# A graph network of seven layers: the 8-head layer as a 4-stage pipeline with its scores inside the head columns, and the 4-head layers' destination scores held on chip

## The chip, the core and the metric

The program runs on one core of a Trainium2 chip. Times are microseconds (us) on the device for one execution of the whole kernel. The core's engines run side by side and wait for each other by semaphores: TensorE (PE, matrix products; PEld is its weight load), VectorE (DVE), ScalarE (ACT), GpSimd (POOL), and SyncE (SP), which here issues DMAs only.

## The reference

x has 3125 nodes of 256 numbers. There are 53125 edges, sorted by destination. Seven layers follow each other: one attention layer with 8 heads and edge attributes, three averaging layers, one normalized sum, two attention layers with 4 heads; after some of them come a residual and a layer norm. The 8-head layer, with `seg` a sum or a maximum over the edges of one destination:

```
h = x @ W.T                                   # 8 heads of 32
enc = relu(edge_attr @ edge_W.T + edge_b)     # per edge, 8 heads of 32
alpha = leaky(h[src].a_src + h[dst].a_dst + (enc * h[dst]).sum(-1))
ex = exp(alpha - segmax(alpha)[dst])
out = segsum(h[src] * ex / segsum(ex)[dst])
```

The 4-head layers have alpha = leaky(el[src] + er[dst]), without the edge term, and a residual and an ELU behind. The sum layers add x[src] over the edges of a destination.

## The kernel before

Edges are cut into 416 tiles of 128, a tile's edges on the 128 partitions, and 8 tiles (T) make a group: 52 groups (NG) a layer. Node values stand transposed in `acc`, features on partitions. For each layer a node stage (`node_pe`, `node_act`, `node_dve`) builds a table in HBM, one row of 256 features and some scores per node, and the edge stage then goes through the groups.

GpSimd runs all gathers: one indirect DMA a tile brings the 128 source rows (L1377, `rows<-table,src_idx`). In the 8-head layer, layer 0, a second one brings the 128 destination rows (L1367, `drows<-table,dst_idx`), since the edge term needs h[dst]. They stand in one queue, in the program's order: eight of L1367, eight of L1377, for each group. Two buffers of source rows serve layer 0 and four the others (ROW_BUFS); a gather into a buffer waits for `rows_free`.

Layer 0's edge stage is `edge_pe`, `edge_act`, `edge_dve`. TensorE makes enc from the attributes (L470, `encode`, f32 with 4 rows); VectorE multiplies it with h[dst] and reduces by head (`score_half`, L919 and L924), then adds the scores that stand in the gathered rows. The maximum over a destination's edges is found by turning the scores (L482), two scans along the edges (L964, L965), a carry from tile to tile on one partition (L975, L976), and a second turn with the carries in it (L492, L495). ScalarE takes the exponent into PSUM (`ex_ps`), VectorE multiplies it into the source rows (`messages`, L905, eight a group), and TensorE sums by a one-hot of the destinations (L404, L408). One group's chain is run through before the next one's scores, except for `encode` and half of `score_half`.

The 4-head layers (`gat_pe`, `gat_act`, `gat_dve`) are a pipeline already: while group g is summed, group g+1 has its scores and group g+2 its destinations. There the destination scores come by a product: a tile's edges go to at most 128 neighbouring nodes, and `turned_hots` (L1012) compares `high_row`, the edges' place among these on every partition, with the partition's number. The result times the scores of those nodes (`near`, three bf16 parts, L541) gives er[dst]. SP loads both, with the penalties `pens` that keep scans within a destination, once `seg_free` says that the maxima of two groups before are done (L1280 to L1288). The rows of `near` are gathered once a layer, stored to HBM in another order (`near_rows`), and loaded again a group at a time.

Each engine's order is that of its code; loops are unrolled by two or four groups, and a queue runs strictly in its order. `further_windows` (L356) reads the count of 128-node windows of a group into a register (L358) on TensorE and VectorE.

## Time and profile before

| | |
|---|---|
| median of 3 runs | 5509.58 us (5505.05 to 5515.52) |
| the profiled execution | 5501.23 us, of which the span of its instructions is 5499.2 |
| TensorE, VectorE, ScalarE, GpSimd busy | 67%, 41%, 18%, 61% of the span |
| share of the chain that ended last | GpSimd 45%, "issue" 19%, TensorE 17%, VectorE 11%, DMA 4% |
| TensorE clock granted, whole execution | 0.73 |

An engine's busy time counts its instructions and not its registers, branches, semaphores or DMA issues; "issue" is time in which the engine waits for nothing that the profile shows. The chain goes back from the last instruction to what released each step. The clock is a share of 2.4 GHz, and at any time one of two levels, 1.0 or 0.5 (1.2 GHz).

### The profile page before, as it was taken

How to read it: one execution, taken by the hardware profiler on the slowest of the kernel's cores; microseconds unless marked ns; L12 is line 12 of the kernel's file. 1: busy time of each engine (PE TensorE's matmuls, PEld its weight loads, DVE VectorE, ACT ScalarE, POOL GpSimd, SP SyncE). 2: the span in 40 equal slices, each digit the busy share in tenths (PEclk: the TensorE clock that was granted, in tenths of full speed). 3: DMA queues.
4: the chain of work that ended last, by engine and by line, in shares of the span. 5: the costliest groups of instructions: out<-in, count | busy, mean ns of one | idle time of the engine just before them, and what ended most of it. 6: DMA issues, size and time to landing. Idle time of an engine off the chain costs nothing.

```text
span 5499.2 us, 66855 instructions
## 1 busy us (share of the span) xinstructions
PE 3673.2 (67%) x16350; PEld 2695.0 (49%) x16351; DVE 2259.0 (41%) x6651; ACT 1016.1 (18%) x2763; POOL 3366.6 (61%) x3409
## 2 busy tenths in 40 slices
PE   4878787776666656666566555665587776677765
PEld 3666666654444444444444334444355554455543
DVE  2666666643222222222222332222265555555554
ACT  1222212222000110001000110000243332333332
POOL 2777777720777567773777217774277771777740
PEclk8666666666777887778777767777687776677775
DMA  3333333310333233332333113332255551555530
GB/s 124 113 113 112 113 112 112 112 43 31 105 105 104 81 97 105 105 105 74 105 104 105 44 35 105 105 104 67 78 145 142 139 142 50 154 142 147 145 81 19
DMA packets 332933, 553.52 MB, mean 101 GB/s; under 512 B 175666, under 2 KB 211562, under 8 KB 332306
## 3 DMA queue, kind: packets, MB, share of 16 engines
q0 software_dynamic: 160384, 449.20, 28.4%
q1 hardware_dynamic: 172386, 102.66, 6.9%
q14 instruction: 123, 1.01, 0.1%
q8 instruction: 40, 0.66, 0.1%
HBM read 521.42 MB, written 30.20 MB: 100 GB/s over the span
## 4 chain that ended last, share of the span: by engine, by line
POOL 45%; issue 19%; PE 17%; DVE 11%; DMA 4%; ACT 2%; DVEq 1%; SPq 0%; POOLq 0%; ACTq 0%
POOL rows L1377 42%; PE ps L701 3%; POOL drows L1367 3%; PE ps L577 2%; PE ps L688 2%; DMA rows<-table,src_idx 2%; PE ps L470 2%; PE ps L666 2%; DMA drows<-table,dst_idx 2%; PE ps L672 2%; DVE rows L905 1%; PE ps L650 1%; PE ps L678 1%; DVE rows L1057 1%; DVE inv L1158 1%
## 5 line engine op out<-in xcount | busy, mean ns | idle before, releaser
L1377 POOL DMA_INDIRECT rows<-table,src_idx x2912 | 2948.3, 1012 | 1448.7 <-issue 872.2
L414 PE MATMUL ps<-rows,attr 128*128 128x256 f32 x3328 | 1184.5, 533 | 762.7 <-DMA rows<-table,src_idx 517.0
L414 PEld LDWEIGHTS ps<-rows,attr 128*128 128x128 f32 x3328 | 905.8, 279 | 1008.0 <-DVE attr L833 589.0
L842 DVE TENSOR_TENSOR acc<-acc,ps 128x256 f32 x260 | 108.6, 418 | 1515.7 <-PE ps L421 1515.7
L1367 POOL DMA_INDIRECT drows<-table,dst_idx x416 | 394.0, 947 | 210.1 <-issue 117.6
L775 ACT ACTIVATE rows<-ps 128x256 f32<-128x256 f32 x208 | 79.7, 383 | 2055.5 <-PE ps L414 2055.5
L833 DVE TENSOR_SCALAR attr<-iota,local 128x128 f32<-128x128 f32 x1664 | 352.3, 300 | 199.9 <-issue 183.9
L470 PE MATMUL ps<-w_edge,attr 4*128 4x256 f32 x832 | 304.0, 524 | 78.5 <-DVEq L923 71.0
L577 PE MATMUL ps<-rows,w_roots 128*128 128x260 f32 x832 | 317.6, 534 | 25.2 <-DVE rows L1057 25.0
L577 PE MATMUL ps<-rows,attr 128*128 128x260 f32 x832 | 311.4, 525 | 33.8 <-DVE rows L1057 33.7
L404 PE MATMUL ps<-rows 128*128 128x128 f32 x1664 | 311.6, 373 | 0.0
L404 PEld LDWEIGHTS ps<-rows 128*128 128x128 f32 x1664 | 301.7, 285 | 1.3
L470 PEld LDWEIGHTS ps<-w_edge,attr 4*128 4x128 f32 x832 | 203.7, 257 | 138.9 <-DVEq L923 80.2
L1057 DVE TENSOR_TENSOR rows<-rows 128x1024 f32<-128x1024 f32 x208 | 250.2, 1203 | 2.4 <-ACT rows L752 1.3
L577 PEld LDWEIGHTS ps<-rows,w_roots 128*128 128x128 f32 x832 | 205.8, 265 | 82.2 <-DVE rows L1057 34.5
L577 PEld LDWEIGHTS ps<-rows,attr 128*128 128x128 f32 x832 | 200.4, 258 | 88.5 <-DVE rows L1057 41.0
L701 PE MATMUL ps<-w_table,rows 128*128 128x256 f32 (+2 forms) x700 | 190.7, 436 | 60.6 <-DVE rows L1182 36.5
L717 ACT ACTIVATE rows<-iota,local 128x128 f32<-128x128 f32 x416 | 127.1, 388 | 486.0 <-DVEq L879 486.0
L701 PEld LDWEIGHTS ps<-w_table,rows 128*128 128x128 f32 x700 | 150.6, 220 | 92.9 <-DVE rows L1182 37.5
L666 PE MATMUL ps<-rows,mean_w 128*128 128x512 f32 (+1 forms) x160 | 88.4, 729 | 110.8 <-DVE rows L1185 44.0
L905 DVE TENSOR_TENSOR rows<-rows,ps 128x256 f32<-128x256 f32 x416 | 142.3, 413 | 46.4 <-ACT ps L727 46.4
L919 DVE SCALAR_TENSOR_TENSOR rows<-ps,drows 128x512 f32<-128x512 f32 x208 | 133.0, 678 | 67.3 <-DMA drows<-table,dst_idx 67.3
(213 smaller groups left out, 4156.4 us busy)
## 6 DMA issues: line engine op xcount, KB each, us to landing
drows<-in_tiles SPq DMA_DIRECT2D x104, 512.0 KB
rows<-table,src_idx POOLq DMA_INDIRECT x2912
table<-rows SPq DMA_DIRECT2D x20, 640.0 KB, 3.3
drows<-table,dst_idx POOLq DMA_INDIRECT x416, 2.8
table<-rows SPq DMA_DIRECT2D x10, 660.0 KB, 3.4
pens<-pen_rows SPq DMA_DIRECT2D x104, 48.1 KB
table<-rows SPq DMA_DIRECT2D x5, 680.0 KB, 3.4
gat_pen_row<-pen_ends SPq DMA_DIRECT2D x208, 0.1 KB
```

What stands on the lines that cost most here:

```text
L404: ins = mm(sum_ps[par % 2 if kind == "sum" else 0][f], lhs[:, f * P:(f + 1) * P], hot, start=k == 0, stop=k == T - 1)
L414: ins = mm(node_ps[par % 2], sum_hot[:, par % 2, k, :], src_rows(l, par)[:, k, 0:D], start=k == 0, stop=k == T - 1)
L470: ins = mm(enc_ps[q][:, j, :], attr[:, par, k * P:(k + 1) * P], w_edge[:, :], start=True, stop=True)
L577: ins = mm(gat_node_ps[par], gat_hot[par][:, k, :], src_rows(l, b)[:, k, 0:D + H], start=k == 0, stop=k == T - 1)
L666: ins = mm(wide(0)[:, lo:lo + n], mean_w[:, :], v[:, f, lo:lo + n], start=f == 0, stop=f == 1)
L701: ins = mm(ps[:, b, 0:w], x[:, f, k * P:(k + 1) * P], w_table[s + 1][:, f, 0:w], start=f == 0, stop=f == 1)
L833: return V.tensor_scalar(hot, iota[:, 0:P] if w is None else iota[:, bass.ds(w * P, P)], local[:, bass.ds(g * T + k, 1)], None, ALU.is_equal)
L905: V.tensor_tensor(msg[:, k, :].rearrange("p (h d) -> p h d", h=H), src_rows(l, par)[:, k, 0:D].rearrange("p (h d) -> p h d", h=H), ex_ps[p ...
L919: products.append(ch.done(V.scalar_tensor_tensor(prod[:, 2 * q:2 * q + 2, :], enc_ps[q], 0.0, drows[:, hf, 2 * q:2 * q + 2, 0:D], ALU.max, ...
L1057: V.tensor_tensor(x[:, :, 0:D].rearrange("p t (h d) -> p t h d", h=H), x[:, :, 0:D].rearrange("p t (h d) -> p t h d", h=H), x[:, :, D:D + ...
L1367: pool.indirect_dma_start(drows[:, k // 4, k % 4, :], None, tables[l][:, :], bass.IndirectOffsetOnAxis(ap=dst_idx[:, g * T + k:g * T + k + ...
L1377: pool.indirect_dma_start(src_rows(l, par)[:, k, :], None, tables[l][:, :], bass.IndirectOffsetOnAxis(ap=src_idx[:, g * T + k:g * T + k + ...
```

## The change

Layer 0 becomes a pipeline of four stages: in the step of group g, the sums of g, the maxima of n = g+1, the edge scores of m = g+2, and the turned one-hot of g+3. h[dst] is no longer gathered. SP loads, for each tile, the 128 neighbouring rows of the table from the tile's first destination on (`spans`; the row's number is read from `tile_base` into a register), and TensorE spreads them to the edges with a turned one-hot (`spread`). A table row is now 8 source scores and 8 heads of 33 columns, the first of them the head's destination score; enc has a 1 there, so that one product and one reduction of 33 give the whole score (`products`, `reductions`). The attributes and their weights are split into three bf16 parts at the start, stored to HBM and multiplied as 36 rows (`encode`). The exponents go into the source rows themselves, where `messages` reads them from SBUF, four tiles at once. Layer 0 has four buffers of source rows, `dst_seg8` and `dst_mark8` give way to the penalties of the 4-head layers, and the carries go through `edge_perm` as an added row.

In the 4-head layers the gathered `near` rows are turned by 48 products once a layer, held in `near_all`, and copied a group at a time by ScalarE (`near_group`). `high_row` is bf16 in all three layers.

What the core of the diff looks like:

```diff
-SEG_BEFORE = {0: 0, 5: 24 * NG, 6: 64 * NG}
-SEG_LOADS = {0: 48, 5: 80, 6: 80}
+SEG_BEFORE = {0: 0, 5: 24 * NG, 6: 56 * NG}
+SEG_LOADS = {0: 48, 5: 64, 6: 64}
...
-ROW_BUFS = [2 if k[0] == "gat_edge" else SUM_BUFS for k in LAYERS]
+ROW_BUFS = [SUM_BUFS] * NL
...
+        high_rows = sb("high_rows", [P, 2 * T * P], BF16)
...
+            def encode(m, j, h, q):
+                par, turn = pair_of(j, h)
+                if q == 0:
+                    pe.wait_ge(attr_landed[par], 16 * (turn + 1))
+                if not (q == 0 and isinstance(m, int) and m == 0):
+                    pe.wait_ge(enc_copied, 4 * m + q)
+                for i in range(2):
+                    k = 2 * q + i
+                    ins = mm(enc_ps[:, i, :], attr[:, par, k * P:(k + 1) * P], w_enc[:, :], start=True, stop=True)
+                ins.then_inc(enc_ready, 1)
+            def spread(m, j, h, q):
+                par, turn = pair_of(j, h)
+                if q == 0:
+                    pe.wait_ge(edge_turned_ready, m + 1)
+                pe.wait_ge(span_landed[q], 32 * (m + 1))
+                if not (q == 0 and isinstance(m, int) and m == 0):
+                    pe.wait_ge(prod_ready, 4 * m + q)
+                for i in range(2):
+                    k = 2 * q + i
+                    ins = mm(ps[:, i, 0:TW], edge_turned[:, par, k, :], spans[:, k, :], start=True, stop=True)
+                ins.then_inc(h_ready, 1)
...
+            def step(g, h, j):
+                n = None if is_last(g) else g + 1
+                m = None if n is None or is_last(n) else n + 1
+                of_m = (m, *next_group(j, h, 2))
+                if m is not None:
+                    encode(*of_m, 0)
+                    spread(*of_m, 0)
+                    encode(*of_m, 1)
+                sums(g, j, 0, range(0, 4))
+                if n is not None:
+                    turn_scores(n)
+                if m is not None:
+                    spread(*of_m, 1)
+                    encode(*of_m, 2)
+                if n is not None:
+                    edges(n)
+                if m is not None:
+                    spread(*of_m, 2)
+                    encode(*of_m, 3)
+                if n is not None:
+                    carries(n)
+                sums(g, j, 1, range(4, 6))
+                sum_tiles(j % 2, j, range(6, 8)).then_inc(node_ready, 1)
+                if m is not None:
+                    spread(*of_m, 3)
+                if n is not None:
+                    turn_back(n)
+                turn_sums(g, j)
+                if n is not None:
+                    rescales(n, j + 1)
...
+            def turned_hots(x, j, h):
+                par, turn = pair_of(j, h)
+                dve.wait_ge(high_landed[par], 16 * (turn + 1))
+                V.tensor_scalar(edge_turned[:, par, :, :].rearrange("p t e -> p (t e)"), high_row[:, par, :], rank[:, 0:1],
+                                None, ALU.is_equal).then_inc(edge_turned_ready, 1)
+            def products(m, q):
+                at = 4 * m + q
+                dve.wait_ge(enc_copied, at + 1)
+                dve.wait_ge(h_ready, at + 1)
+                V.tensor_tensor(prod[:, q % 2, :, :], enc[:, q % 2, :, :], h_ps[:, :, H:TW], ALU.mult).then_inc(prod_ready, 1)
+            def reductions(m, q):
+                if q == 0 and not (isinstance(m, int) and m == 0):
+                    dve.wait_ge(al_ready, m)
+                dve.wait_ge(prod_ready, 4 * m + q + 1)
+                V.tensor_reduce(grid(al)[:, 2 * q:2 * q + 2, :], prod[:, q % 2, :, :].rearrange("p t (h d) -> p t h d", h=H),
+                                AX.X, ALU.add).then_inc(reduced, 1)
...
+            def messages(g, b, half):
+                if half == 0:
+                    dve.wait_ge(ex_ready, g + 1)
+                x = src_rows(l, b)[:, 4 * half:4 * half + 4, :]
+                z = x[:, :, H:TW].rearrange("p t (h d) -> p t h d", h=H)[:, :, :, 1:HEAD]
+                V.tensor_tensor(z, z, x[:, :, 0:H].unsqueeze(3).broadcast_to([P, 4, H, D // H]), ALU.mult).then_inc(msg_ready, 1)
...
+            def step(g, h, j):
+                n = None if is_last(g) else g + 1
+                m = None if n is None or is_last(n) else n + 1
+                of_n, of_x = next_group(j, h, 1), next_group(j, h, 3)
+                messages(g, j, 0)
+                if m is not None and not is_last(m):
+                    turned_hots(m + 1, *of_x)
+                if not (isinstance(g, int) and g == 0):
+                    add_group(g - 1, (j - 1) % 2)
+                if m is not None:
+                    products(m, 0)
+                if n is not None:
+                    edge_scores(n, *of_n)
+                messages(g, j, 1)
+                if m is not None:
+                    reductions(m, 0)
+                if n is not None:
+                    scans(n, *of_n)
+                if m is not None:
+                    products(m, 1)
+                if n is not None:
+                    carry(n, of_n[0] % 2)
+                if m is not None:
+                    reductions(m, 1)
+                    products(m, 2)
+                if n is not None:
+                    maxima(n, of_n[0] % 2)
+                if m is not None:
+                    reductions(m, 2)
+                rescale_node(g, j % 2)
+                if m is not None:
+                    products(m, 3)
+                    reductions(m, 3)
...
-            def messages(g, par):
-                dve.wait_ge(ex_ready, ag + g + 1)
-                    V.tensor_tensor(msg[:, k, :].rearrange("p (h d) -> p h d", h=H),
-                                    src_rows(l, par)[:, k, 0:D].rearrange("p (h d) -> p h d", h=H),
-                                    ex_ps[par][:, k * H:(k + 1) * H].unsqueeze(2).broadcast_to([P, H, D // H]),
-                                    ALU.mult).then_inc(tile_ready, 1)
-                dve.wait_ge(tile_ready, TILES * l + T * g + T)
-                dve.sem_inc(rows_free, 1)
-                rescale_node(g, par)
...
-            def score_half(g, hf):
-                dve.wait_ge(dst_landed[hf], 64 * (g + 1))
-                products = []
-                for q in range(2):
-                    dve.wait_ge(enc_ready, g * T // 2 + 2 * hf + q + 1)
-                    products.append(ch.done(V.scalar_tensor_tensor(
-                        prod[:, 2 * q:2 * q + 2, :], enc_ps[q], 0.0, drows[:, hf, 2 * q:2 * q + 2, 0:D], ALU.max, ALU.mult)))
-                for q in range(2):
-                    ch.wait(products[q])
-                    dve.sem_inc(enc_free, 1)
-                    red = V.tensor_reduce(grid(al)[:, 4 * hf + 2 * q:4 * hf + 2 * q + 2, :],
-                                          prod[:, 2 * q:2 * q + 2, :].rearrange("p t (h d) -> p t h d", h=H), AX.X, ALU.add)
-                ch.then(red)
-                ch.then(V.tensor_tensor(grid(al2)[:, 4 * hf:4 * hf + 4, :], grid(al)[:, 4 * hf:4 * hf + 4, :],
-                                        drows[:, hf, :, D + 8:D + 16], ALU.add))
-                dve.sem_inc(drows_free, 1)
...
+            def edge_tables(x, h, par):
+                early = isinstance(x, int)
+                if not early:
+                    sp.wait_ge(edge_turned_ready, x - 1)
+                sp.dma_start(high_row[:, par, :], in_tiles[bass.ds(x, 1), :].partition_broadcast(P)).then_inc(high_landed[par], 16)
+                if not early:
+                    sp.wait_ge(enc_ready, 4 * x - 4)
+                sp.dma_start(attr[:, par, :], attr_parts[:, bass.ds(x * T * P, T * P)]).then_inc(attr_landed[par], 16)
+                for q in range(4):
+                    if not (early and x == 0):
+                        sp.wait_ge(h_ready, 4 * x + q - 3)
+                    for k in (2 * q, 2 * q + 1):
+                        node = sp.value_load(tile_base[0:1, bass.ds(x * T + k, 1)], min_val=0, max_val=NPAD - P)
+                        sp.dma_start(spans[:, k, :], tables[0][bass.ds(node, P), :]).then_inc(span_landed[q], 16)
+                sp.wait_ge(seg_free, x + 1)
+                sp.dma_start(pens[0:T * 8, par, :], pen_rows[bass.ds(x * T, T), :].unsqueeze(1).broadcast_to([T, 8, PENS])
+                             ).then_inc(seg_landed[par], 16)
+                for j in range(2):
+                    at = (2 * par + j) * 8 * SLOTS
+                    sp.dma_start(edge_pen_row[0:1, at:at + 8 * SLOTS].rearrange("o (h s) -> o h s", h=8)[:, :, 1 - j:SLOTS - j],
+                                 pen_ends[j:j + 1, bass.ds(x * T, T)].unsqueeze(1).broadcast_to([1, 8, T])
...
+                                 ).then_inc(seg_landed[par], 16)
...
-                    sp.wait_ge(near_gathered, 64 * (l - 4))
-                    sp.dma_start(near_rows.rearrange("(p j) w -> p j w", j=4), near_of_tile).then_inc(near_written, 16)
-                    sp.wait_ge(near_written, 16 * (l - 4))
-                    group_loop(sp, seg)
+                    pair_loop(sp, seg)
...
-                    if kind == "gat_edge":
-                        for k in range(T):
-                            if k % 4 == 0 and g > 0:
-                                wait_alone(pool, drows_free, 2 * g - 1 + k // 4)
-                            pool.indirect_dma_start(
-                                drows[:, k // 4, k % 4, :], None, tables[l][:, :],
-                                bass.IndirectOffsetOnAxis(ap=dst_idx[:, g * T + k:g * T + k + 1], axis=0)
-                                ).then_inc(dst_landed[k // 4], 16)
...
-                        wait_alone(pool, near_written, 16 * (l - 4))
+                        wait_alone(pool, near_turned, 4 * (l - 4))
...
+            def near_group(n, par):
...
+                nc.scalar.activation(near[:, par, :, :], near_all[:, bass.ds(n * T, T), :], ACT.Copy).then_inc(near_copied, 1)
...
+            for rest, part_of in ((attr_rest, attr_part), (w_edge_rest, w_edge_part)):
+                for k in range(PARTS):
+                    ch.then(V.tensor_copy(part_of[:, k, :], rest))
+                    if k < PARTS - 1:
+                        ch.then(V.tensor_tensor(rest, rest, part_of[:, k, :], ALU.subtract))
```

How the change moves instructions, at three places.

SyncE, layer 0, the loads of one group, before (`dseg` and `marks` are the destinations that the penalties were made of, `attr` the edge attributes):

```order
L1291 ISA [waits seg_free]
L1291 DMA dseg<-in_dst_seg 64x130
L1292 ISA
L1292 DMA marks<-in_dst_mark 1x144
L1294 ISA
L1294 DMA attr<-in_attrT 4x1024
```

and now, from the last span (`rT<-table`) of a group to the first load of the next (`pens` and `edge_pen_row` are penalties, `high_rows` the edges' places for the turned one-hot):

```order
L1503 TENSOR_LOAD tile_base
L1503 ISA x2
L1504 ISA
L1504 DMA rT<-table 128x272
L1505 REGISTER_ALU
L1506 ISA [waits seg_free]
L1506 DMA pens<-pen_rows 64x1x385
L1510 DMA edge_pen_row<-pen_ends 1x8x8
L1510 ISA
L1510 DMA edge_pen_row<-pen_ends 1x8x8
L1495 ISA [waits edge_turned_ready]
L1495 DMA high_rows<-in_tiles 128x1024
```

The wait for `seg_free` now stands behind eight span loads, and ahead of the `high_rows` that the next one-hot is made of.

TensorE, layer 0, from a group's carries on, before (`fwd`, `carry_th`, `shifted` belong to the maxima; L404 are the sums):

```order
L492 MATMUL ps<-one,carry_th 64x1 [waits carry_ready]
L492 MATMUL ps<-one,carry_th 64x1
L495 MATMUL ps<-ident,shifted 128x64 [waits shift_ready]
L498 MATMUL ps<-rescale_e,head_of 128x1 [waits ex_ready]
L498 MATMUL ps<-rescale_e,head_of 128x1
L499 MATMUL ps<-rescale_e,ident 8x1
L404 MATMUL ps<-rows 128x128 [waits tile_ready,onehot_ready]
L404 MATMUL ps<-rows 128x128
L404 MATMUL ps<-rows 128x128 [waits tile_ready]
```

and now (L485 are the sums of group g, L450 the last quarter of the spread of g+2):

```order
L469 MATMUL ps<-one,carry_th 64x1 [waits carry_ready]
L469 MATMUL ps<-one,carry_th 64x1
L485 MATMUL ps<-rows,rT 128x272 [waits msg_ready]
L485 MATMUL ps<-rows,rT 128x272 x3
L450 MATMUL ps<-rT,attr 128x272 [waits prod_ready,span_landed3]
L450 MATMUL ps<-rT,attr 128x272
L474 MATMUL ps<-ident,shifted 128x64 [waits shift_ready]
```

Between the carries and the turn back of a group now stand six products of 272 columns, which belong to two other groups.

VectorE, layer 0, the messages and what follows them, before:

```order
L905 TENSOR_TENSOR rows<-rows,ps 128x256 [waits ex_ready]
L905 TENSOR_TENSOR rows<-rows,ps 128x256 x7
L846 TENSOR_LOAD base [waits tile_ready]
L846 ISA x2
L850 ISA [waits added,resc_copied]
L850 TENSOR_TENSOR acc<-acc,resc_f 128x2
L852 REGISTER_ALU
L852 TENSOR_TENSOR den<-den,resc_h 8x1
```

and now, at the start of a step (L1059 messages, L997 the turned one-hot, L1073 and L1075 the window's additions):

```order
L1059 TENSOR_TENSOR rows<-rows 128x4x8x32 [waits ex_ready]
L997 TENSOR_SCALAR attr<-high_rows,rank 128x1024 [waits high_landed0]
L1079 TENSOR_LOAD base
L1079 ISA x2
L1073 ISA [waits sum_ready,rescaled,added]
L1073 TENSOR_TENSOR den<-den,ps 9x128
L1075 REGISTER_ALU
L1075 TENSOR_TENSOR acc<-acc,ps 128x2x128
```

Behind the first half of the messages the engine waits for a load, and with it everything that follows in the step.

## Rows read from the trace of the kernel before

**Rows 1.** windows by stage; columns: length, busy us, TensorE clock, DMA share, GB/s

```profile
91.00:1167.00 1076.00, 844.68 (x4160) 684.22 (x4160) 723.43 (x2393) 222.41 (x719) 800.81 (x832) 0.66 0.39 110
...
3951.00:4567.00 616.00, 465.60 (x3213) 323.43 (x3213) 342.38 (x1013) 227.44 (x702) 487.58 (x417) 0.76 0.54 145
```

**Rows 2.** GpSimd groups, layer 0: xcount, then busy us, mean ns, idle before

```profile
L1377 POOL DMA_INDIRECT rows<-table,src_idx x276 | 271.3, 983 | 84.1 <-issue 84.1
L1367 POOL DMA_INDIRECT drows<-table,dst_idx x276 | 261.1, 946 | 84.1 <-issue 78.3 <-DVEq L929 5.8
```

**Rows 3.** groups by line, first 4-head layer, 4100 to 4500 us

```profile
L1377 POOL DMA_INDIRECT rows<-table,src_idx x268 | 319.1, 1191 | 81.7 <-issue 78.9 <-DVEq L1101 2.7
...
L1057 DVE TENSOR_TENSOR rows<-rows 128x1024 f32<-128x1024 f32 x67 | 80.6, 1203 | 0.0
...
L1012 DVE TENSOR_SCALAR attr<-drows,rank 128x1024 bf16<-128x1024 f32 x33 | 24.2, 733 | 0.0
```

**Rows 4.** timeline, first 4-head layer: start us, length us, engine, line, [idle before]

```profile
4302.08 0.73 SPq L1280 DMA_DIRECT2D pens<-pen_rows  x1
4302.19 0.73 DVE L1012 TENSOR_SCALAR attr<-drows,rank 128x1024 bf16<-128x1024 f32 x1
...
4302.37 1.37 POOL L1377 DMA_INDIRECT rows<-table,src_idx  x1 [0.30 <-issue]
...
4302.99 1.43 SPq L1284 DMA_DIRECT2D gat_pen_row<-pen_ends  x2
...
4304.61 0.35 SPq L1287 DMA_DIRECT2D drows<-in_tiles  x1
...
4307.27 3.44 PE L577 MATMUL ps<-rows,attr 128*128 128x260 f32 x8 [0.78 <-DVE rows L1057]
...
4308.38 0.41 DVE L1025 TENSOR_TENSOR_SCAN fwd<-pens,ps 32x128 f32<-32x128 f32 x1 [0.65 <-issue]
```

**Rows 5.** groups by line, VectorE, layer 0, 400 to 1100 us

```profile
L919 DVE SCALAR_TENSOR_TENSOR rows<-ps,drows 128x512 f32<-128x512 f32 x138 | 88.2, 678 | 42.8 <-DMA drows<-table,dst_idx 42.8
L924 DVE TENSOR_REDUCE al<-rows 128x16 f32<-128x512 f32 x138 | 87.1, 670 | 0.0
...
L964 DVE TENSOR_TENSOR_SCAN fwd<-pens,ps 64x128 f32<-64x128 f32 x35 | 14.4, 413 | 25.6 <-issue 25.6
...
L975 DVE TENSOR_TENSOR_SCAN carry_row<-pen_row,edge_row 1x72 f32<-1x72 f32 x35 | 11.0, 315 | 1.2
...
L954 DVE TENSOR_TENSOR al<-al,rows 128x64 f32<-128x64 f32 x34 | 7.7, 225 | 7.8 <-DVE al L927 6.0 <-DMA rows<-table,src_idx 1.8
```

**Rows 6.** line L358 (window count): ns min/median/max, first, last start

```profile
L358 DVEq TENSOR_LOAD <-windows x34: 299/301/314, 4103.1 to 4498.5; - x34
```

**Rows 7.** the timeline of layer 0

```profile
143.38 0.58 PE L492 MATMUL ps<-one,carry_th 1*64 1x1 f32 x4
```

**Rows 8.** the chain that ended last, after layer 0: start us, us, what

```profile
1167.48 4.15 DVE inv L1158
...
1205.90 4.33 PE ps L701 x20
```

**Rows 9.** DMA issues: KB each, median us from issue to landing

```profile
table<-rows SPq DMA_DIRECT2D x20, 640.0 KB, 3.3
drows<-table,dst_idx POOLq DMA_INDIRECT x416, 2.8
```

**Rows 10.** the chain that ended last, before layer 0

```profile
27.62 1.07 DVE rT L1443
...
87.09 3.40 DMA table<-rows
```

**Rows 11.** the windows, two stretches of layer 0

```profile
603.30:617.00 13.70, 9.87 (x40) 8.11 (x40) 8.68 (x30) 3.32 (x11) 10.35 (x12) 0.50 0.39 112
617.00:623.80 6.80, 5.96 (x42) 4.57 (x41) 4.87 (x16) 0.42 (x2) 5.28 (x6) 1.00 0.40 111
```

More of the change, by code:

```diff
@@ L59 @@
 FROM_ACT_STAGES = [3, 4, 5, 6]
-LOADS = 25
+LOADS = 27
 LOADED = 16 * LOADS
@@ L734, in gat_act @@
+            act.wait_ge(aside, ASIDE)
+            nc.scalar.activation(enc.rearrange("p b t (h d) -> p (b t h) d", h=H)[:, :, 0:1], unit[:, :].unsqueeze(2).broadcast_to([P, 4 * H, 1]), ACT.Copy)
+            for q in range(4):
+                encoded(0, q)
+            hot(0, 0, 0)
+            hot(0, 0, 1)
+            for q in range(4):
+                encoded(1, q)
+            weights(0, 0)
+            rescales(0, 0)
+            gat_loop(act, step)
         def gat_act(act, l):
@@ new lines, in edge_dve @@
+            edge_row = edge_perm[TH:TH + 1, :, :, :]
+            V.memset(fwd[TH:TH + 1, :], 1.0)
+            V.memset(bwd[TH:TH + 1, :], 1.0)
+            ch.then(V.memset(edge_row, 0.0))
+            ch.then(V.memset(edge_row[:, 0, :, 0:1], -BIG))
+            ch.then(V.memset(edge_row[:, 1, :, T:SLOTS], -BIG))
+            turned_hots(0, 0, 0)
+            for q in range(4):
+                products(0, q)
+                reductions(0, q)
+            turned_hots(1, 1, 0)
+            turned_hots(2, 2, 0)
@@ L994, in edge_dve, with hot_group, step @@
-            V.memset(edge_row[:, :], -BIG)
-            ch.then(V.memset(pen_row[:, :], -BIG))
-            group_loop(dve, step, per=CHAIN_STEPS[kind], chain=ch)
-            add_group(NG - 1)
+                dve.sem_inc(rows_free, 1)
+            def hot_group(g, par):
+                for k in range(T):
+                    make_onehot(g, k, None, par).then_inc(tile_ready, 1)
+            def step(g, h, par):
+                if not is_last(g):
+                    hot_group(g + 1, par + 1)
+                add_group(g, par)
```

763 lines of the change are left out of this document (425 added, 338 removed).

## The prediction

> **What bounds the kernel now.** I read the windows by stage first, then the chain of waits, the groups by line in a stretch of each kind, and the timeline. Layer 0, the 8-head layer, takes 1076 us with GpSimd busy 801 us on 832 gathers [rows 1]. A gather takes 0.95 to 0.98 us, and behind each the engine has some 0.3 us of idle time put down to "issue" (84.1 us over 276 gathers) [rows 2]. Sixteen gathers a group, eight for the sources and eight for the destinations, therefore fill 8 x (0.95 + 0.30) + 8 x (0.98 + 0.30) = 20.2 us, and 52 groups 1052 of the 1076 us: GpSimd is the bound there, and the other engines fit beside it.
>
> In the first 4-head layer 416 gathers take 616 us [rows 1]. There a gather takes 1.19 us [rows 3]; idle time behind it is the same, and almost none of it is a wait for VectorE (2.7 of 81.7 us) [rows 3]. So GpSimd is the bound there too: 8 x (1.19 + 0.30) = 11.9 us a group, of which 52 make 619. What makes its gathers longer is seen in the timeline: the gather beside L1012 took 1.37 us [rows 4].
>
> **The change, part by part.**
>
> *Layer 0, GpSimd.* Its 416 destination gathers go; eight gathers a group are left, 10.0 us, and up to 12 us if messages and one-hots lengthen them as in the 4-head layers. That alone would take over 400 us off. The question is what becomes the bound.
>
> The trace shows the lengthening before any rule does: 1.37 us against 0.95, beside a VectorE instruction that reads SBUF alone [rows 2, 4]. By the Trainium skill, page "SBUF — State Buffer", section "SBUF: two separate sides", a VectorE instruction with two SBUF inputs, or in a mode that uses both ports, holds a port pair that GpSimd needs to write descriptors, which speaks against this change, since layer 0's messages read their weights from PSUM before and from SBUF now; the trace agrees with it at 1.37 us. By that rule GpSimd would wait at most the 3.1 us of these instructions, 13 us a group, still under what follows.
>
> *Layer 0, VectorE.* A step now has two messages (1.20 each, the shape of L1057), a one-hot of 1024 (0.73, L1012; between that and twice it), the window's two additions (256 and 128 elements, 0.67, an estimate between L919's 512 and L954's 64), four products and four reductions of 528 elements (0.70 and 0.69 each, from L919 and L924 by 528/512), scores 0.45 (two like L954), two scans like L964 0.80, the carry 1.1 (two scans like L975, two copies), maxima 1.45 and the node 0.3 (seven small ones, estimated at L954's to L964's 0.2 to 0.4), and two look-ups after which the engine idles 0.65 [rows 3 to 5]: 14.8 us. TensorE has 16 f32 products of 272 columns, 0.46 us each at 2.4 GHz (ten of 256 took 4.33) and 0.90 at 1.2 GHz (four of 260 took 3.44) [rows 4, 8], 7.4 or 14.4 us, with 3 to 5 us of small ones. Neither reaches 20.2.
>
> *Layer 0, SP.* Here I expect the new bound. In one turn of its loop SP loads the spans of group x, waits for the maxima of group x-2 (seg_free), loads the penalties, and only then, as the first thing of the next turn, sends high_row of group x+1. VectorE needs that one at the start of the next step, as its second instruction, and everything behind it in the step waits. So there is a ring once a step:
> - from the landing of high_row to the carry, on VectorE: one-hot 0.73, additions 0.67, look-up 0.65, products 0.70, scores 0.45, messages 1.20, reduction 0.69, scans 0.80, products 0.70, carry 1.1, less 0.3 because neighbours overlap (138 L919 have 88.2 us of busy time, 0.64 each, not 0.68) [rows 3, 4, 5]: 7.4 us;
> - TensorE: the carries 0.58 [rows 7] and 0.2 to start, then six products, four sums and the last quarter of the spread, 2.8 us at 2.4 GHz or 5.4 at 1.2: 3.6 to 6.2. The clock in layer 0 goes between the two levels within a group [rows 11], and stood at 0.76 in the 4-head layer, whose TensorE list is the nearest [rows 1]; I take 4.8;
> - SP: the last two tiles of the spans wait for that spread. Each has a look-up, 0.30 bare [rows 6] and 0.65 with registers and branch on VectorE [rows 4], and an issue of 0.35 [rows 4]; I take 0.95 and twice that. From the penalties' issue to high_row's are 2.53 us in the 4-head layers (4302.08 to 4304.61) [rows 4], and 0.2 for the loop: 4.6;
> - the landing: 2.8 us for 139 KB, 3.3 for 640 KB [rows 9]; high_row is 256 KB: 2.8.
>
> The ring is 7.4 + 4.8 + 4.6 + 2.8 = **19.6 us**, against 20.2 before: the gathers leave the path, and a transfer takes their place. Its bounds are 18.4 (TensorE at 2.4 GHz all through) and 21.6 (at 1.2 GHz all through, with 0.6 more in VectorE's waits for it).
>
> *Ahead of layer 0.* The split of the edge attributes into three bf16 parts stands on VectorE before the tables can be built: five operations on 1664 columns, 1.07 us for 1024 [rows 10], at most 8.7, with five smaller ones and constants some 10. Estimates are 3 for two more loads, and 4 for nine stores of 426 KB that SP awaits before it may store the first table (640 KB land in 3.3 [rows 9], and most of these pass while TensorE builds): 18 us (10 to 27), all on the path. From the table's landing (its last store took 3.40 us [rows 10]) SP issues two groups of spans, 16 x 0.95 with their other tables 23 us, the first edge chain runs, and its maxima release high_row of group 3 at 39 us. Then 48 turns of the ring, and the last steps without it, 49 us. Layer 0: 18 + 39 + 48 x 19.6 + 49 = 1047, so **-29 us**.
>
> *4-head layers.* The scores turned once take away a 24 KB load a group on SP and add a small copy on ScalarE; nothing waits for either now, as GpSimd is the bound, so this is worth nothing by itself. What can help is that high_row becomes bf16, if that shortens L1012 and so the gathers. Lengthening is 8 x (1.19 - 0.95) = 1.9 us a group for 2 x 1.20 + 0.73 = 3.14 us of such instructions, 0.6 for each; L1012 accounts for 0.45 us of it, 47 us over 104 groups. No row has this instruction with bf16 at both ends, so 0 to -47; I take **-15**, near the end of no change, since only the input's width differs. Page "VectorE: DVE Perf Modes" of the Trainium skill, section "What auto-detection actually checks", has the mode depend on both ends being 16 bits wide, and by its table (its estimate: half the time) it would be -23; no run here shows it yet. The turning itself (48 products, four copies) lies beside the first gathers, which run 40 us ahead; if that cover fails it costs some 10 us a layer.
>
> Stages between layers and the four sum layers are unchanged.
>
> **Sum.** The profiled execution took 5501 us (span 5499): 5501 - 29 - 15 = 5457. The median of the runs shown lies 8 us over it, so I forecast **5465**.
>
> **Rivals.**
> 1. *The ring doesn't bind* (high_row lands in time because SP or the landing is quicker than the rows I took). Then VectorE's 14.8, with waits 15.5, sets the step: 18 + 35 + 51 x 15.5 + 6 = 850, -226, and 5268 as a median. For: 1.9 us of SP's part is an estimate. Against: it would have to shrink by 4 us of 12. Chance 0.15.
> 2. *The ring binds at the low clock*: TensorE waits for VectorE, which waits for high_row, some 5 us a step, so its clock may fall just before each carry. Then 21.6 us: 1143, +67, and 5561: slower. It decides from 20.5 us a turn on, where 48 turns and 106 us of ends stand 15 over the 1076, as much as the 4-head layers give. For: two thirds of a group at 1.2 GHz in layer 0 [rows 11]; small delays all add. Against: TensorE has no long gap between the scores and the last spread, and in layer 0 the clock rose after a stretch with 9.87 of 13.70 us busy [rows 11]. Chance 0.30.
> 3. *The 4-head part does nothing* (the one-hot keeps its 0.73): 5480; within the forecast's own range.
>
> **How the numbers follow.** Forecast 0.55, of which ends in 0.2% (about what a measurement here can tell from no change, 11 us) hold 0.12; rival 1 0.15; rival 2 0.30. Faster 0.58, same 0.12, slower 0.30. The forecast's own range, 18.8 to 20.3 us a turn, is 5427 to 5499. The range for 8 in 10 goes from 5350 (17.3 us a turn, into rival 1) to 5565 (rival 2).
>
> **What would show it.** Right: in layer 0 VectorE idles some 3 to 4 us a step before the one-hot from high_row, ended by that DMA; groups come every 19 to 20 us; GpSimd is idle, waiting for free rows, for over a third of it; the start moves by 18 us. Wrong: the longest idle time is elsewhere, a group takes under 17 us (rival 1), or over 20.3 with TensorE near 0.5 from the scores to the spread (rival 2). In the 4-head layers the gather's mean would fall from 1.19 towards 1.1.

## The result, and the profile after

The changed kernel takes 5689.58 us (median of 8 runs, 5685.08 to 5701.64), the kernel before 5511.1 us beside it: a ratio of 1.0326 (95% interval 1.0315 to 1.0338). It is slower by 3.3%, and the time lies above the stated range. The profiled execution took 5681.45 us, its span 5679.7, which is 180.5 over that of before.

The windows show where. Columns: stretch in us, its length, then busy time of TensorE, its weight loads, VectorE, ScalarE and GpSimd with their instructions, TensorE's clock, DMA share, GB/s.

```profile
91.00:1345.00 1254.00, 892.85 (x2985) 555.92 (x2984) 655.07 (x1461) 368.56 (x997) 410.93 (x416) 0.71 0.40 112
4130.00:4740.00 610.00, 454.75 (x2962) 309.55 (x2962) 337.56 (x1018) 265.87 (x719) 466.49 (x419) 0.74 0.45 122
400.00:1200.00 800.00, 575.25 (x1913) 358.74 (x1911) 418.46 (x928) 233.27 (x635) 261.97 (x265) 0.71 0.39 112
```

Layer 0 now lasts 1254 us, not 1076 [rows 1]: 178 of the 180. GpSimd's gathers are halved, and none of the engines is busy for more than 72% of the time. The list of waits of 400 to 1200 us says who waits for whom (total us, times, longest):

```profile
POOL rows L1600 <- DVEq L1104: 452.3, 33, 14.4
...
PE ps L457 <- issue: 199.7, 33, 7.3
DVE attr L997 <- DMA high_rows<-in_tiles: 171.2, 34, 6.2
...
DVE norm L1005 <- PE ps L450: 125.4, 67, 3.4
```

Once a turn VectorE waits for high_row (L997), TensorE stands still ahead of the turned scores (L457) until VectorE has made them (199.7 / 33 = 6.1 us a turn, 7.3 at the longest), and GpSimd waits for free rows. The timeline of one turn, from the landing of one high_row to the next, shows the ring closed (start, length, engine, line; SPq rows are issues):

```profile
722.14 0.76 DVE L997 TENSOR_SCALAR attr<-high_rows,rank 128x1024 f32<-128x1024 bf16 x1 [2.64 <-DMA high_rows<-in_tiles]
...
726.06 0.27 PE L457 MATMUL ps<-ident,al 128*64 128x128 f32 x1 [2.91 <-issue]
...
729.08 2.16 PE L450 MATMUL ps<-rT,attr 128*128 128x272 f32 x4
...
729.86 0.27 DVE L1039 COPY carry_th<-carry_row 1x128 f32<-1x128 f32 x1
...
731.17 0.60 PE L437 MATMUL ps<-w_enc,norm 36*128 36x256 bf16 x2
...
731.70 0.58 PE L469 MATMUL ps<-one,carry_th 1*64 1x1 f32 x4
...
732.21 4.00 PE L485 MATMUL ps<-rows,rT 128*128 128x272 f32 x8
...
736.00 1.62 PE L450 MATMUL ps<-rT,attr 128*128 128x272 f32 x4
...
740.18 0.71 SPq L1506 DMA_DIRECT2D pens<-pen_rows  x1
...
741.00 1.51 SPq L1510 DMA_DIRECT2D edge_pen_row<-pen_ends  x2
743.17 0.34 SPq L1495 DMA_DIRECT2D high_rows<-in_tiles  x1
...
746.19 0.75 DVE L997 TENSOR_SCALAR attr<-high_rows,rank 128x1024 f32<-128x1024 bf16 x1 [5.89 <-DMA high_rows<-in_tiles]
...
749.67 0.39 PE L457 MATMUL ps<-ident,al 128*64 128x128 f32 x1 [7.05 <-issue]
```

From L997 to the end of the carry on VectorE (730.13) are 8.0 us; until TensorE starts the carries (L469), behind a spread and an encoding, 1.6; until the last spread ends (737.62) 5.9; SyncE's two span loads, penalties and issue of high_row 5.6; the landing 3.0. Over 40 turns between 300 and 1250 us, taken in the same way, the means are 8.1 + 1.4 + 5.9 + 5.3 + 3.2 = 23.9 us. In one turn of four, as in this one, TensorE's idle time is split: 2.74 us ahead of four sums (719.56), 2.91 ahead of the scores. In the other three it is one wait of 6.6 to 7.3 us ahead of the scores, as in the next turn (749.67). The eight products of the sums (four products, two records each) take 4.00 us here, the 1.2 GHz price; from the carries to the last spread's end the granted clock is 0.55, nearly all of it the lower level:

```profile
731.70:737.62 5.92, 5.92 (x18) 4.39 (x17) 2.57 (x9) 1.23 (x5) 2.84 (x3) 0.55 0.51 146
```

In the 4-head layers the one-hot fell from 733 ns [rows 3] to 469, but the first scores of a layer come late. The group of the one-hot, the waits of GpSimd (4130 to 4740 us) and the timeline of that layer's start:

```profile
L1231 DVE TENSOR_SCALAR attr<-high_rows,rank 128x1024 bf16<-128x1024 bf16 x52 | 24.4, 469 | 8.3 <-DMA high_rows<-in_tiles 8.3
```

```profile
POOL rows L1600 <- issue: 120.4, 395, 0.3
POOL rows L1600 <- DVEq L1320: 16.0, 20, 10.2
POOL rows L1600 <- PE ps L705: 2.1, 1, 2.1
```

```profile
4141.52 23.87 ACT L907 ACTIVATE norm<-ps 128x1248 bf16<-128x1248 f32 x4 [18.34 <-PE ps L705]
...
4166.74 0.19 DVE L1238 TENSOR_TENSOR al<-ps,rows 128x32 f32<-128x32 f32 x1 [29.92 <-PE ps L616]
```

ScalarE's four copies of the turned scores take 6 us each, one behind the other, so VectorE sits idle for 29.92 us and GpSimd has a hole of 10.2 us and one of 2.1. The gathers of the two 4-head layers, each before and then now (busy time and mean, then idle time):

```profile
L1377 POOL DMA_INDIRECT rows<-table,src_idx x416 | 487.3, 1171 | 127.2 <-issue 121.2 <-DVEq L1101 5.7 <-DMA near_rows<-rows 0.3
L1600 POOL DMA_INDIRECT rows<-table,src_idx x416 | 463.6, 1114 | 138.5 <-issue 120.4 <-DVEq L1320 16.0 <-PE ps L705 2.1
...
L1377 POOL DMA_INDIRECT rows<-table,src_idx x416 | 475.5, 1143 | 127.5 <-issue 119.4 <-DVEq L1101 8.0
L1600 POOL DMA_INDIRECT rows<-table,src_idx x416 | 477.2, 1147 | 139.0 <-issue 122.2 <-DVEq L1320 14.3 <-PE ps L705 2.4
```

In both layers the gathers idle some 11 us longer. In the first they are busy 23.7 us less, in the second 1.7 us more. So from the first gather of the first 4-head layer to that of the second the time fell from 740.1 to 726.4 us, and from there to the end it rose from 807.5 to 819.5. The two layers together give 2 us.

### The profile page after: what moved, and what is told of

Same layout as the page of the kernel before. It is cut to its first block, busy times and chain, and to the rows that moved or that the text cites. A ratio compares the mean times of both kernels' runs of the same rounds, so it can differ in the third digit from the quotient of the medians.

```text
span 5679.7 us, 64634 instructions
## 1 busy us (share of the span) xinstructions
PE 3697.9 (65%) x14626; PEld 2537.6 (45%) x14627; DVE 2189.5 (39%) x5739; ACT 1222.8 (22%) x3032; POOL 2960.9 (52%) x2993
## 4 chain that ended last, share of the span: by engine, by line
POOL 39%; PE 27%; issue 20%; DVE 6%; DMA 3%; ACT 2%; SPq 1%; DVEq 1%; POOLq 0%; ACTq 0%
POOL rows L1600 39%; PE ps L485 6%; PE ps L450 5%; PE ps L784 3%; PE ps L771 2%; DMA rows<-table,src_idx 2%; PE ps L755 2%; PE ps L749 1%; PE ps L651 1%; PE ps L437 1%; PE ps L733 1%; PE ps L761 1%; ACT norm L907 1%; DVE inv L1369 1%; DVE rows L1420 1%
## 5 line engine op out<-in xcount | busy, mean ns | idle before, releaser
L1179 DVE TENSOR_TENSOR acc<-acc,ps 128x256 f32 x208 | 87.8, 422 | 1517.2 <-PE ps L580 1517.2
L1174 DVE TENSOR_SCALAR attr<-iota,local 128x128 f32<-128x128 f32 x1664 | 355.2, 302 | 199.7 <-issue 183.8
L450 PE MATMUL ps<-rT,attr 128*128 128x272 f32 x832 | 360.2, 575 | 5.1 <-DVE attr L997 1.8
L485 PE MATMUL ps<-rows,rT 128*128 128x272 f32 x832 | 329.1, 561 | 28.0 <-DVE rows L1059 28.0
L485 PEld LDWEIGHTS ps<-rows,rT 128*128 128x128 f32 x832 | 212.9, 268 | 92.0 <-DVE rows L1059 36.3
L450 PEld LDWEIGHTS ps<-rT,attr 128*128 128x128 f32 x832 | 216.4, 280 | 80.9 <-issue 27.3
L1005 DVE TENSOR_TENSOR norm<-rT,ps 128x528 f32<-128x528 f32 x208 | 146.1, 702 | 237.1 <-PE ps L450 189.7
L457 PE MATMUL ps<-ident,al 128*64 128x128 f32 x52 | 19.1, 368 | 308.8 <-issue 299.8
L800 ACT ACTIVATE rT<-iota,local 128x128 f32<-128x128 f32 x416 | 131.9, 389 | 339.7 <-DVEq L1103 339.7
L813 ACT ACTIVATE rT<-ps 128x512 f32<-128x512 f32 x208 | 124.3, 597 | 247.8 <-PE ps L437 247.0
L874 ACT ACTIVATE w_roots<-iota,local 128x128 f32<-128x128 f32 x416 | 127.2, 388 | 169.7 <-DVEq L1319 169.7
```

The costliest lines, as they stand in the source:

```text
L450: ins = mm(ps[:, i, 0:TW], edge_turned[:, par, k, :], spans[:, k, :], start=True, stop=True)
L485: ins = mm(edge_node_ps[par], edge_hot[par][:, k, :], src_rows(l, b)[:, k, 0:TW], start=k == 0, stop=k == T - 1)
L800: ins = nc.scalar.activation(edge_hot[par][:, k, :], iota[:, 0:P], ACT.Abs, scale=-1.0, bias=local[:, bass.ds(g * T + k, 1)])
L813: nc.scalar.activation(enc[:, q % 2, :, :].rearrange("p t (h d) -> p t h d", h=H)[:, :, :, 1:HEAD], enc_ps.rearrange("p t (h d) -> p t h d ...
L874: ins = nc.scalar.activation(gat_hot[par][:, k, :], iota[:, 0:P], ACT.Abs, scale=-1.0, bias=local[:, bass.ds(g * T + k, 1)])
L1005: V.tensor_tensor(prod[:, q % 2, :, :], enc[:, q % 2, :, :], h_ps[:, :, H:TW], ALU.mult).then_inc(prod_ready, 1)
```

## The experiments

Theory A is the ring of the prediction: the turn of layer 0 goes through SyncE's queue, at the price of TensorE's low clock. Theory B is that TensorE and VectorE set the turn by themselves and high_row lands late only because all of it is late. All ratios are to the kernel before, run beside each; the changed kernel stands at 1.0326.

**high_row a turn earlier.** In SyncE's loop:

```diff
-            def edge_tables(x, h, par):
-                early = isinstance(x, int)
-                if not early:
+            def load_high(x, par):
+                if not (isinstance(x, int) and x < 2):
                     sp.wait_ge(edge_turned_ready, x - 1)
                 sp.dma_start(high_row[:, par, :], ...)
...
+            def edge_tables(x, h, par):
...
+                if isinstance(x, int) and x == 0:
+                    load_high(0, 0)
+                if not (isinstance(x, int) and x == NG - 1):
+                    load_high(x + 1, 1 - par)
```

> Theory A (the ring through SyncE): a turn of layer 0 is 8.1 us (one-hot to the carry's end) + 1.4 (to TensorE's carries) + 5.9 (to the end of the last quarter's spread) + 5.3 (SyncE, to the issue of high_row) + 3.2 (landing) = 23.9 us. With high_row of the next group sent a whole turn of SyncE's loop earlier, the ring is open: VectorE's own 14.8 us and its waits for TensorE are left, 16 to 20 us a turn, 48 x 4 to 8 = 190 to 380 us less: 5310 to 5500 us. Theory B (the chain between TensorE and VectorE sets the step, and high_row lands late only because all of it is late): no change, 5680 to 5700.

It took 5180.1 us, a ratio of 0.9425 (0.9409 to 0.9441): below the lower end of what theory A expected, and theory B is out. Its windows and VectorE's waits, both of 400 to 800 us:

```profile
400.00:800.00 400.00, 358.08 (x1638) 234.78 (x1638) 346.14 (x807) 196.87 (x545) 235.88 (x230) 0.94 0.67 193
```

```profile
DVE norm L1005 <- PE ps L450: 23.2, 30, 2.2
DVE rows L1059 <- issue: 19.7, 7, 3.3
```

The wait for high_row is gone, the clock stands at 0.94 in place of 0.71, and a turn takes 13.9 us, 10 less. VectorE waited 171.2 / 34 = 5.0 us a turn for high_row; another 2.9 us came off its waits for the spread (125.4 us in 33.5 turns before, 23.2 in 29 now), which TensorE now makes at the higher clock. Of the last 2 us some 0.5 came off its busy time (418.46 us in 33.5 turns, 346.14 in 29), the rest off shorter waits. What bounds the turn now is not shown: TensorE is busy 90% of these 400 us and VectorE 87%, and of the chain that ended last TensorE's sums and spreads (L485, L450) hold 27.3 and 19.2%. The version beats both kernels.

**high_row ahead of the penalties only.** The same load, issued behind the spans of the turn and ahead of the wait for seg_free:

```diff
+                if not (isinstance(x, int) and x == NG - 1):
+                    load_high(x + 1, 1 - par)
                 sp.wait_ge(seg_free, x + 1)
                 sp.dma_start(pens[0:T * 8, par, :], ...)
```

> high_row of the next group is sent behind the spans of this one, ahead of the wait for seg_free, the penalties and their ends. Theory A: the leg of SyncE loses 0.75 + 1.35 + 0.3 to 0.9 us for the issues and the loop, about 2.8 us a turn, so 21.1 us, and 48 x 2.8 = 135 less: 5555 us (5530 to 5575). Theory B: no change, 5680 to 5700.

5506.11 us, 1.0016 (1.0006 to 1.0025): 170 us less than the changed kernel, 35 more than expected. SyncE's leg went from 5.3 to 2.5 us, as it should. The mean turn is 20.2 us, 3.7 less. The surplus is TensorE's clock: its two legs take 6.4 us in the mean, where the changed kernel has 1.4 + 5.9. Six of the 40 turns ran these legs wholly at 2.4 GHz, in 0.5 + 3.3 us, and took 17.5 to 18.0 us.

**Four more look-ups on SyncE**, between spans and penalties:

```diff
+    for k in range(4):
+        sp.value_load(tile_base[0:1, bass.ds(x * T + k, 1)], ...)
     sp.wait_ge(seg_free, x + 1)
```

> Four more look-ups of a tile's base on SyncE a group, between the spans and the penalties; their values are not used. One takes 0.62 us there. Theory A: 4 x 0.62 = 2.5 us more a turn, 26.4 us, and 49 x 2.5 = 120 more: 5810 us (5790 to 5830). Theory B: no change, since SyncE waits some 10 us of each turn: 5680 to 5700.

5799.59 us, 1.0555 (1.0538 to 1.0573), 126 us more than the changed kernel. SyncE's leg grew by 2.3 us, and the turn by 2.3. An engine that waits 10 us of each turn sets the time with every instruction of this leg.

**The sums behind the last spread**, on TensorE:

```diff
     carries(n)
+    spread(*of_m, 3)
     sums(g, j, 1, range(4, 6))
     sum_tiles(j % 2, j, range(6, 8)).then_inc(node_ready, 1)
-    spread(*of_m, 3)
```

> TensorE makes the last quarter of the spread right behind the carries, and the second half of the sums behind it. Theory A: the leg from the carries to the spread's end loses the four sums, 4.0 of its 5.9 us, so about 20.1 us a turn, unless the sums, which now end later, hold up something else: 48 x 3.8 = 180 less, 5510 us (5490 to 5560). Theory B (TensorE's whole list of a step is what counts, in whatever order): no change, 5680 to 5700.

5510.97 us, 1.0027 (1.0015 to 1.0038), 164 us less. The leg from the carries to the spread's end is 2.7 us in place of 5.9, and the turn 20.5.

**Is it the clock?** 20 products without use ahead of TensorE's wait for the scores:

```diff
     pe.wait_ge(resc_copied, n)
+    for k in range(20):
+        mm(alT_ps[0:TH, :], ident[:, 0:TH], ident[:, :], start=True, stop=True)
     wait_alone(pe, al_ready, n + 1)
```

> The changed kernel, with 20 products of 128 columns more on TensorE a step, written where the turned scores go and overwritten by them, just ahead of the wait in which TensorE now idles 7.2 us a turn. Theory A1 (the idle time ahead of the scores lets TensorE's clock fall to 1.2 GHz, and the ring then pays its 7.3 us of TensorE at that level): the clock stays up, the two legs of TensorE shrink from 1.4 + 5.9 to about 1.0 + 3.2 us, a turn takes 20.8 us, 48 x 3.1 = 150 less than the changed kernel: 0.973 of it, a ratio to the kernel before of 1.005 (0.995 to 1.015). Theory A0 (the clock has nothing to do with that wait, or is low for another cause): the legs stay, and the ratio is 1.033 or, if the products come in the way, above it.

5655.61 us, 1.0285 (1.0270 to 1.0301): inconclusive by its mean, between what A1 and A0 expected, but telling turn by turn. Windows of two neighbouring turns, each followed by TensorE's two legs in it:

```profile
336.30:357.40 21.10, 20.62 (x131) 16.32 (x131) 12.54 (x28) 6.89 (x19) 7.88 (x8) 0.96 0.47 128
344.90:348.60 3.70, 3.70 (x20) 2.69 (x19) 3.29 (x10) 2.37 (x7) 2.81 (x3) 1.00 0.83 227
357.40:380.90 23.50, 20.59 (x97) 14.29 (x96) 12.34 (x28) 7.00 (x19) 7.89 (x8) 0.78 0.39 113
364.90:372.70 7.80, 7.80 (x23) 4.99 (x21) 3.58 (x12) 2.32 (x6) 4.15 (x5) 0.54 0.54 165
```

The same legs took 3.7 us at 1.00 and 7.6, of the window's 7.8, at 0.54. In the first turn the 20 products (two records each) lasted 5.3 us and ran on until the scores; in the second they were done in 4.6 us, TensorE stood still for 2.6, and the clock fell behind that. So the filler was too short:

```profile
336.41 5.34 PE L457 MATMUL ps<-ident 128*64 128x128 f32 x40
...
341.68 0.30 PE L459 MATMUL ps<-ident,al 128*64 128x128 f32 x1
...
360.94 0.27 PE L459 MATMUL ps<-ident,al 128*64 128x128 f32 x1 [2.61 <-DVE al L1021]
```

**The same with 32 products.**

> The changed kernel with 32 products in place of 20 ahead of the scores. With 20, TensorE idled 0.17 us before the scores in the one turn of four that then ran at 2.4 GHz (ring 21.1 us), and 2.8 us in the three in which the clock fell (23.2 to 24.3 us): at 2.4 GHz 20 products last only 4.6 of the 7.2 us. Theory A1: 32 products (7.4 us at 2.4 GHz) fill the wait in every turn, the clock stays up, a turn takes 21.1 to 21.6 us, 48 x 2.5 = 120 less than the changed kernel, a ratio to the kernel before of 1.010 (1.005 to 1.018). Theory A0 (the clock falls for another cause than this idle time, or the products start at 1.2 GHz, last 13.8 us and hold the scores up): 1.0285 or above.

5559.56 us, 1.0110 (1.0093 to 1.0127): 1664 useless products, 32 for each of 52 groups, make the changed kernel 2.1% faster. From 400 to 1200 us:

```profile
400.00:1200.00 800.00, 747.03 (x4635) 575.89 (x4635) 469.24 (x1068) 264.10 (x729) 291.32 (x296) 0.96 0.44 124
```

Of 40 turns that begin from 319 to 1140 us, 28 now take 19.4 to 20.2 us, with 7.4 + 0.5 + 3.3 + 5.3 + 3.2. In ten, one of four, the products start late and hold the scores up, and the turn takes 23.3 to 25.1; in the other two the clock fell for a part of TensorE's legs, and they take 21.5 and 23.0. That the idle time ahead of the scores lets the clock fall, and what that costs, is shown: 19.7 us a turn with it filled, 23.9 without. By the Trainium skill, page "TensorE: Matmul & The Clock Gate", section "HAM oscillation — how this bites in real kernels", a wait between two bursts of work sends the clock down, so that each round of a loop starts at the low level; the trace agrees, at 0.54 behind 2.6 us without work and 1.00 behind none.

**The bf16 high_row alone**, in the kernel before:

```diff
-        high_row = drows_all[:, 0:2 * T * P]...
+        high_row = drows_all[:, 0:T * P].bitcast(BF16)...
-        in_tiles = nc.dram_tensor("in_tiles", (NG, T * P), F32, ...)
+        in_tiles = nc.dram_tensor("in_tiles", (NG, T * P), BF16, ...)
```

> The kernel before, with high_row of the 4-head layers in bf16 and nothing else changed. The one-hot should take 0.47 us in place of 0.73, as in the changed kernel. Theory: a gather that stands beside it is shortened by as much, so at most 8 layers' halves: 104 groups x 0.26 = 27 us less, 0.995 of the kernel before; as the prediction had it 15 less, 0.997. Rival (GpSimd's lengthening depends on where the gathers fall beside the messages, which shifts with any change): within 0.2% of no change, either side.

5484.82 us, 0.9979 (0.9970 to 0.9988): 12 us less, where 15 were forecast. That is clear of no change, but at the edge of the 0.2% that the rival allows. The gathers' busy time fell by 2.6 us in the first 4-head layer and by 4.1 in the second (487.3 to 484.7, 475.5 to 471.4), so a part of the gain is where the forecast had it; that all of it is, is not shown. The one-hot in its trace:

```profile
L1012 DVE TENSOR_SCALAR attr<-drows,rank 128x1024 bf16<-128x1024 bf16 x49 | 23.1, 472 | 0.0
```

**Two of the four copies on VectorE**, with high_row sent ahead:

```diff
-            for j in range(4):
+            for j in (0, 2):
                 nc.scalar.activation(near_all...[:, j, :, :, :], near_ps[j % 2], ACT.Copy)
...
+            for j in (1, 3):
+                V.tensor_copy(near_all...[:, j, :, :, :], near_ps[j % 2])
```

> high_row sent ahead as in the first experiment, and in the 4-head layers two of the four copies of the turned neighbour scores are made by VectorE beside ScalarE's two. Theory: the first scores of such a layer wait for four copies of 6 us in a row, which costs the gathers a hole of 10.3 us and one of 2.2 a layer; with two pairs beside each other the scores come 12 us earlier, both holes close, 2 x 12 = 24 less than with high_row ahead alone: a ratio to the kernel before of 0.938. Rival: the first groups are held up by something else (the loads of the tables, the first one-hot), and the ratio stays at 0.9425.

5178.89 us, 0.9424 (0.9403 to 0.9445), against 0.9425 with high_row ahead alone: the 24 us did not come, though of the 12.5 to 12.8 us of holes a layer only 3.0 are left. The gathers of the first 4-head layer and, behind it, of the second, each first with high_row ahead alone, then with this edit too:

```profile
L1612 POOL DMA_INDIRECT rows<-table,src_idx x416 | 465.1, 1118 | 138.6 <-issue 120.6 <-DVEq L1320 16.2 <-PE ps L705 1.8
L1619 POOL DMA_INDIRECT rows<-table,src_idx x416 | 467.9, 1125 | 129.4 <-issue 121.0 <-DVEq L1323 8.5
```

```profile
L1612 POOL DMA_INDIRECT rows<-table,src_idx x416 | 476.8, 1146 | 138.9 <-issue 121.8 <-DVEq L1320 14.8 <-PE ps L705 2.2
L1619 POOL DMA_INDIRECT rows<-table,src_idx x416 | 485.8, 1168 | 129.4 <-issue 122.8 <-DVEq L1323 6.6
```

In the first layer the gathers idle 9.2 us less and are busy 2.8 us longer, in the second 9.5 less and 9.0 longer. The holes were real, and what closing them gave was lost again in the second layer to gathers that took longer, in the first only in part. Those 7 us are within the interval of the ratio. Why the gathers took longer, beside which of VectorE's instructions, was not taken apart.

**The one-hot of layer 0 on ScalarE**, with high_row ahead:

```diff
-    V.tensor_scalar(edge_turned..., high_row[:, par, :], rank[:, 0:1], None, ALU.is_equal)
+    nc.scalar.activation(flat, high_row[:, par, :], ACT.Abs, scale=-1.0, bias=rank[:, 0:1])
+    nc.scalar.activation(flat, flat, ACT.Relu, scale=-1.0, bias=unit[:, :])
```

> high_row sent ahead, and the turned one-hot of layer 0 made by ScalarE in two passes (distance, then one less it) in place of VectorE's 0.75 us. Theory C (with the ring open VectorE's list sets the step: it is busy 346 of 400 us, 12.0 of 13.85 us a turn): 0.75 us less a turn, 48 x 0.75 = 36 less than with high_row ahead alone, a ratio of 0.936. Rival D (TensorE sets it, busy 358 of 400 us, or the chain of both with ScalarE's copies, which two passes of 1.15 us would lengthen): 0.9425 or above.

5244.86 us, 0.9547 (0.9533 to 0.9562), slower than with high_row ahead alone. Theory C, that VectorE's list sets the open ring, is not borne out: the list shrank (318.20 us busy of 400, not 346.14) and the turn grew to 14.5 us. ScalarE's two passes are now 10.9% of the chain that ended last between 400 and 800 us, where ScalarE had no part in it with high_row ahead alone. That fits rival D's second form, a chain that ScalarE's passes lengthen.

**The sums behind the last spread, with high_row ahead:**

> The two edits that shortened the ring most, together: high_row sent ahead, and the second half of the sums behind the last quarter of the spread. With the ring open, VectorE still waits 23.2 us of 400, 0.8 us a turn, for spreads of TensorE. Theory C (VectorE's list and its waits for the spread set the turn of 13.85 us): the last quarter's products come 2 us earlier, some 0.5 us of the turn goes, 48 x 0.5 = 24 less than with high_row ahead alone, a ratio to the kernel before of 0.938. Rival D (TensorE's list, busy 358 of 400 us, sets it in whatever order): 0.9425 as with high_row ahead alone.

5214.22 us, 0.9487 (0.9471 to 0.9503), slower too: theory C's half microsecond isn't there. The turn back of the weights now stands behind the sums, and VectorE at times waits for the weights that ScalarE makes of it, 8.3 us in the 28 turns of 400 to 800 us:

```profile
563.32 1.23 DVE L1059 TENSOR_TENSOR rows<-rows 128x1024 f32<-128x1024 f32 x1 [2.87 <-ACT rows L821]
```

An edit that took 3.4 us off the closed ring costs 0.7 us a turn once it is open. This wait is 0.3 of it; the rest was not traced.

## Why the prediction was wrong

**The bound, and where it went: right.** GpSimd stops being the bound, SyncE's queue takes its place through high_row, and GpSimd idles over half of layer 0. Three edits of single legs moved the turn with the leg, in both directions: +2.3 us by +2.3 (the look-ups), -3.2 by -3.4 (the sums), -2.8 by -3.7 (high_row ahead of the penalties, 0.9 of it from TensorE's clock). The load taken out of the ring took off 10.

**The size of the turn: wrong, and with it the sign.** The forecast had 7.4 + 4.8 + 4.6 + 2.8 = 19.6; measured are 8.1 + 7.3 + 5.3 + 3.2 = 23.9. The step that failed is TensorE's term, "I take 4.8": 2.5 of the 4.3 us. It was taken between the clock's two levels, by the mean of another layer. But the ring's own wait puts TensorE's legs at the low level (0.55 above), and there they take 1.4 + 5.9 = 7.3. That is more than the 6.2 of the prediction's own bound, as the carries, once made, stand 1.4 us behind a spread and an encoding, where 0.2 had been put. At 2.4 GHz the ring measures 7.4 + 0.5 + 3.3 + 5.3 + 3.2 = 19.7, next to the forecast.

**The other terms** were each short. VectorE 0.7, since it waits for TensorE's slower spreads: where these run at 2.4 GHz, it takes the 7.4 forecast. SyncE 0.7: a span costs 1.17 us from one issue to the next (738.43 to 739.60), not 0.95, and from the penalties' issue to that of high_row are 2.99 (740.18 to 743.17), not 2.53 + 0.2. The landing 0.4: 3.2 us for 256 KB (page, DMA issues):

```profile
high_rows<-in_tiles SPq DMA_DIRECT2D x156, 256.0 KB, 3.2
```

**The ends** came out nearly: from 91 us to the issue of the fourth high_row (150.58) 60 us, with 57 forecast, of two errors that go against each other. The table's last store starts at 101.44, not 87.09 [rows 10], so the start moved by 14.4 us, not 18; from its landing to the fourth high_row are 45.7, not 39. The steps behind the last high_row (1292.33) take 53, with 49.

```profile
101.44 3.41 DMA table<-rows
```

So 48 x 4.2 = 202 of the 207 us by which layer 0 missed its 1047 are the turn.

**Rival 2 came true**, and was priced too low: 21.6 us a turn, a total of 5561. Its bound for the low clock had 6.2 us for TensorE and the short terms of SyncE and of the landing. The range ended there, and should not have: an upper bound of a sum whose terms are all estimated from nearby rows needs room in each. What was held against it, that TensorE has no long gap between the scores and the last spread, was true and beside the point: the gap, 6.6 to 7.3 us in three turns of four, lies ahead of the scores, and the clock is low behind it.

**Rival 1**, the open ring, is the first experiment. It had 15.5 us a turn and 5268; it is 13.9 and 5180. VectorE's list, which was to set it, is 12.0 us (346.14 of 400 at 13.9), not 14.8; whether it sets the turn is not shown.

**The 4-head layers**: -15 forecast, some -2 measured. Two things differ from the forecast. The cover named for the turning failed: "some 10 us a layer" was the price, and the gathers idle 11 us longer in each layer. And the gathers' mean, which was to fall towards 1.1 us, fell in the first layer (1171 to 1114 ns, 23.7 us in all, more than the 15 forecast for both) and not in the second (1143 to 1147), though the one-hot is as short there. Why the second layer's gathers kept their length stays open; the run with two copies on VectorE shows that closing the holes need not bring the time back. By the page "VectorE: DVE Perf Modes" of the Trainium skill, section "What auto-detection actually checks", the faster mode wants every tensor 16 bits wide; the trace agrees in kind, 469 ns in the 4-head layers where both ends are bf16 and 753 in layer 0 where the output is f32, though 469 is not the half of 733.

**GpSimd's gathers** do lengthen beside the messages that read SBUF alone: in the version with the open ring one took 1.89 us beside L1059 (611.06, 1.22 us), the next 0.94. That agrees with the section "SBUF: two separate sides" of the Trainium skill's page "SBUF — State Buffer", named in the prediction, and decided nothing here, since GpSimd had time to spare.

```profile
611.21 1.89 POOL L1612 DMA_INDIRECT rows<-table,src_idx  x1 [0.30 <-issue]
613.40 0.94 POOL L1612 DMA_INDIRECT rows<-table,src_idx  x1 [0.30 <-issue]
```

## What to carry to other kernels

When a gather gives way to loads on a queue, follow that queue for one whole turn: a load that is needed first must not stand behind waits that guard what is needed later; one reordering of a load was worth 8.7% of the changed kernel here. Price TensorE inside a ring at both clock levels, and expect the low one if the ring makes it wait in each turn. An edit that shortens a closed ring may lengthen an open one, so measure again once the bound has moved.

## What the runs showed of the hardware

Products without use made a kernel faster: 32 a step, 7.2 us of them, took the granted clock from 0.71 to 0.96 and 2.1% off the time. A reordering of one 256 KB load moved the clock as much, from 0.71 to 0.94. And closing 9.2 and 9.5 us of GpSimd's idle time in two layers of gathers lengthened the gathers by 2.8 and 9.0 us.
